# Row selection moved from beside the expert gathers to behind the routing's counts, in a graph network with experts

### Which function is being tuned?

```python
x = x + _L0_gnn_ref(_layernorm(x), src, dst, ...)     # edge network, 1250 nodes, 21250 edges
x = x + _L0_ffn_ref(_layernorm(x)[None], ...)[0]      # 16 experts, top 1, capacity 93
x = x + _L1_gnn_ref(_layernorm(x), edge_index, ...)   # two graph convolutions
x = x + _L1_ffn_ref(_layernorm(x)[None], ...)[0]      # 16 experts, top 2

def _L0_ffn_ref(x, switch_w, switch_b, expert_w, expert_b):
    ...
    routes = jnp.argmax(probs, axis=-1)
    pos = jnp.take_along_axis(jnp.cumsum(oh, axis=0), routes[:, None], axis=1)[:, 0] - 1
    keep = pos < capacity
    buf = jnp.zeros((E, capacity, D)).at[routes, pos].set(xf)
    y = jnp.einsum('ecd,efd->ecf', buf, expert_w) + expert_b[:, None, :]
    gathered = y[routes, jnp.minimum(pos, capacity - 1)]
    out = jnp.where(keep[:, None], gathered, xf) * route_probs[:, None]

def _gcn_conv(x, W, b, src, dst, n):
    h = x @ W
    deg = jnp.zeros((n,), x.dtype).at[dst].add(1.0)
    dis = jax.lax.rsqrt(jnp.maximum(deg, 1.0))
    msg = h[src] * (dis[src] * dis[dst])[:, None]
    return jax.ops.segment_sum(msg, dst, num_segments=n) + b
```

### What was edited?

The 30 products of the selection, with a wait for both halves of the routing's positions, go to the end of TensorE's part of the routing block, and leave the end of its part of the experts' block. The residual's six VectorE operations leave `lift` and stand in the experts' block, one piece behind the copy of the turned rows in each of the first three experts. The tile `near` moves to the stage of the experts with them.

```diff
@@ def switch(..., dis, rx): first block, TensorE
                 counts(1)
+                pe.wait_ge(S["to_ok"], 2)
+                for q, n in enumerate((500, 500, 250)):
+                    for t in range(NT):
+                        ins = pe.matmul(PS[0:NS, 5 + q, 0:n], P["sel"][:, t, :].bitcast(F32), A[:, t, 500 * q:500 * q + n], start=(t == 0), stop=(t == NT - 1))
+                ins.then_inc(S["sel_mm"], 1)
@@ second block, VectorE
+                def residual(q, n):
+                    step = Steps(dve, S["near_ok"])
+                    step.n = 2 * q
+                    dve.wait_ge(S["sel_mm"], 1)
+                    at = slice(500 * q, 500 * q + n)
+                    step(dve.tensor_copy(near[:, 0:n], PS[0:NS, 5 + q, 0:n]))
+                    step(dve.tensor_tensor(rx[:, at], PS[0:NS, 5 + q, 0:n], near[:, 0:n].bitcast(F32), ALU.subtract))
...
                 for e in range(NX):
                     if e < NX - 1:
                         turned(e + 1)
+                    if e < 3:
+                        residual(e, (500, 500, 250)[e])
                     dve.wait_ge(S["y_mm"], e + 1)
@@ second block, TensorE
                 ins.then_inc(S["deg_mm"], 1)
-                for q, n in enumerate((500, 500, 250)):
-                    for t in range(NT):
-                        ins = pe.matmul(PS[0:NS, 5 + q, 0:n], P["sel"][:, t, :].bitcast(F32), A[:, t, 500 * q:500 * q + n], start=(t == 0), stop=(t == NT - 1))
-                ins.then_inc(S["sel_mm"], 1)
-                pe.wait_ge(S["sel_mm"], 1)
@@ def lift: VectorE
-                def residual(q, n):
...
                     if t + 2 < NT:
                         normal(t + 2)
-                    if t < 3:
-                        residual(t, (500, 500, 250)[t])
                     dve.wait_ge(S["mm"], t + 1)
@@ def lift: TensorE
                 def chosen(t):
-                    if t == 0:
-                        pe.wait_ge(S["near_ok"], 2)
                     pe.wait_ge(S["lo_ok"], t + 1)
```

More of the change, by code:

```diff
@@ L708, in _, with switch @@
                 second_layer(NT - 1)
-def switch(nc, P, A, X, XH, PS, lg, sww, swbb, sw, swb, sw_in, we, win, ew, eb, xb, yb, dis):
+def switch(nc, P, A, X, XH, PS, lg, sww, swbb, sw, swb, sw_in, we, win, ew, eb, xb, yb, dis, rx):
     with Stage(nc, P, "sw", "deg deg_mm sq sq_ok sel_mm near_ok asum dve rev_ok oh_ok cum_mm var_ok std_ok xh_ok turned xs_ok mm lg_ok first_ok st_ok mv_ok sub_ok exp_ok to_ok eb_in xT xT_ok y_mm y_ok g_ok") as st:
@@ L727, in switch @@
         xs = st.sb("xs", [128, 2, KC * TN])
-        dg, dr = st.sb("dg", [TN, NT]), st.sb("dr", [TN, NT])
+        dg, dr, near = st.sb("dg", [TN, NT]), st.sb("dr", [TN, NT]), st.sb("near", [NS, 500], F32R)
         tok, toi, fri = st.sb("tok", [TN, NT]), st.sb("toi", [TN, NT], I32), st.sb("fri", [TN, NT], I32)
@@ L993, in _, with lift @@
                 ins.then_inc(S["deg_mm"], 1)
-                for q, n in enumerate((500, 500, 250)):
-                    for t in range(NT):
-                        ins = pe.matmul(PS[0:NS, 5 + q, 0:n], P["sel"][:, t, :].bitcast(F32), A[:, t, 500 * q:500 * q + n], start=(t == 0), stop=(t == NT - 1))
-                ins.then_inc(S["sel_mm"], 1)
-                pe.wait_ge(S["sel_mm"], 1)
-def lift(nc, P, X, PS, w, dis, hs, hx, rx, loads, w_in):
-    with Stage(nc, P, "p1", "dve var_ok std_ok xn_ok turned xs_ok mm hi_ok lo_ok sel_mm near_ok hx_ok") as st:
+def lift(nc, P, X, PS, w, dis, hs, hx, loads, w_in):
+    with Stage(nc, P, "p1", "dve var_ok std_ok xn_ok turned xs_ok mm hi_ok lo_ok sel_mm hx_ok") as st:
         S = st.S
@@ L1007, in lift @@
         xn, xs = st.sb("xn", [TN, 3, D]), st.sb("xs", [128, 2, KC * TN])
-        near = st.sb("near", [NS, 500], F32R)
         with st.block() as block:
@@ L1647, in program @@
             with sb("XH0", [TN, NT, D]) as XH, sb("lg0", [TN, NT, NX]) as lg, sb("sww", [128, KC, NX]) as sww, sb("swbb", [TN, NX]) as swbb:
-                switch(nc, P, A, X, XH, PS, lg, sww, swbb, sw, swb, sw_in, we, win, ew, eb, xb0, yb0, dis)
+                switch(nc, P, A, X, XH, PS, lg, sww, swbb, sw, swb, sw_in, we, win, ew, eb, xb0, yb0, dis, rx)
             experts.close()
@@ L1654, in program @@
                 hs = first.enter_context(sb("hs", [TN, 2, NT, D], F32R, "right"))
-                lift(nc, P, X, PS, g1w, dis, hs, hx, rx, ((g1w[:, :, :], g1, g1_in), (g2w[:, :, :], g2, g_in),
+                lift(nc, P, X, PS, g1w, dis, hs, hx, ((g1w[:, :, :], g1, g1_in), (g2w[:, :, :], g2, g_in),
                                                       (g1br[:, :], g1b.broadcast_to([TN, D]), g_in), (g2br[:, :], g2b.broadcast_to([TN, D]), g_in)), g1_in)
```

### What did one profiled run look like?

The page is one execution under the profiler, slowest core; times in us unless marked ns, Lnnn a source line. Parts: engine busy times, 40 slices in busy tenths (PEclk is TensorE's granted clock), DMA queues, the critical chain, the costliest instruction groups (busy, mean ns, idle before and its releaser), DMA issues. The chain is left out here.

```text
span 1120.7 us, 13038 instructions
## 1 busy us (share of the span) xinstructions
PE 806.3 (72%) x3455; PEld 573.4 (51%) x3456; DVE 564.6 (50%) x1326; ACT 218.0 (19%) x470; POOL 473.8 (42%) x429
## 2 busy tenths in 40 slices
PE   3534467621787777877777399798999799289994
PEld 2423356511455555554666144344666577279971
DVE  7874444413688888885364232642333237622222
ACT  3342122100122222222432000011211233111110
POOL 1677777775878777875102730403000003500000
PEclk9665555555899889899555599999999899579997
DMA  9222233234644555541741594412600304556502
GB/s 232 80 103 100 103 108 108 106 109 134 162 136 130 138 135 142 140 125 32 282 161 32 150 365 155 146 40 108 230 0 1 151 1 164 160 207 253 178 11 91
DMA packets 75777, 146.01 MB, mean 130 GB/s; under 512 B 17765, under 2 KB 43223, under 8 KB 72541
## 3 DMA queue, kind: packets, MB, share of 16 engines
q1 hardware_dynamic: 47289, 81.93, 22.6%
q0 software_dynamic: 22656, 44.21, 12.8%
q10 hardware_dynamic: 5748, 18.96, 5.0%
HBM read 94.97 MB, written 50.04 MB: 129 GB/s over the span
## 5 line engine op out<-in xcount | busy, mean ns | idle before, releaser
L185 POOL DMA_INDIRECT work<-hv_dram,we x176 | 207.6, 1180 | 62.1 <-issue 53.3
L179 POOL DMA_INDIRECT rec_dram<-we,posI x168 | 171.3, 1020 | 77.8 <-issue 41.1
L502 PE MATMUL PS<-we 128*125 128x500 bf16 x528 | 136.1, 370 | 71.7 <-DVE we L424 46.3
L502 PEld LDWEIGHTS PS<-we 128*125 128x125 bf16 x528 | 77.8, 150 | 114.8 <-DVE we L424 48.0
L506 PE MATMUL PS<-we 128*125 128x257 f32 x352 | 117.4, 418 | 25.3 <-DVE we L437 25.1
L471 PE MATMUL PS<-work 128*128 128x128 f32 x336 | 76.3, 409 | 58.7 <-DVE work L319 46.9
L471 PEld LDWEIGHTS PS<-work 128*128 128x128 f32 x336 | 71.0, 313 | 69.3 <-DVE work L319 54.0
L424 DVE TENSOR_SCALAR we<-iota_h,we 128x1250 bf16<-128x1250 f16 x176 | 93.5, 593 | 0.0
L506 PEld LDWEIGHTS PS<-we 128*125 128x125 f32 x352 | 57.8, 206 | 48.2 <-issue 33.5
L988 PE MATMUL PS<-we,sw_xbT 128*96 128x512 f32 x128 | 59.9, 613 | 0.1
L325 DVE TENSOR_TENSOR work<-PS,b2r 128x512 f32<-128x512 f32 x42 | 28.7, 684 | 60.2 <-PE PS L471 59.9
(11 more groups left out here) (365 smaller groups left out, 1364.4 us busy)
## 6 DMA issues: line engine op xcount, KB each, us to landing
we<-rec_dram SPq DMA_DIRECT2D x176, 130.0 KB, 2.1
we<-expert_w_d SPq DMA_DIRECT2D x16, 1024.0 KB, 12.3
xb<-zt SPq DMA_DIRECT2D x1, 9216.0 KB, 26.7
A<-xb SPq DMA_DIRECT2D x36, 256.0 KB, 3.2
mix_w<-w_d ACTq DMA_DIRECT2D x4, 2048.0 KB, 7.9
w1a<-w_d SPq DMA_DIRECT2D x1, 4096.0 KB, 13.5
A<-w_d SPq DMA_DIRECT2D x1, 4096.0 KB, 15.1
xb<-zt SPq DMA_DIRECT2D x1, 3072.0 KB, 10.9
```

The lines of the kernel that those rows point to most:

```text
L179: pool.indirect_dma_start(out=rec_dram, out_offset=bass.IndirectOffsetOnAxis(ap=posI[:, k:k + 1], axis=0), in_=pl[:, g % 4, j, :], in_offs ...
L185: pool.indirect_dma_start(out=G[:, g % RG, j, :], out_offset=None, in_=hv_dram, in_offset=bass.IndirectOffsetOnAxis(ap=rec[:, g % RG, j, R ...
L502: pe.matmul(PS[0:TN, q3, 0:n3], oB[:, g % 4, j, 0:TN], oD[:, g % 2, j, 500 * q3:500 * q3 + n3], start=False, stop=True, skip_group_check=True)
```

### What were the times without the change?

| what | value |
|---|---|
| time, median of 3 runs (lowest, highest) | 1124.82 us (1118.64, 1129.76) |
| profiled execution: its own time, its span | 1122.46 us, 1120.7 us |
| PE (TensorE) busy | 806.3 us (72%) |
| DVE (VectorE) busy | 564.6 us (50%) |
| POOL (GpSimd) busy | 473.8 us (42%) |
| ACT (ScalarE) busy | 218.0 us (19%) |
| expert products, L988, 128 instructions | 59.9 us busy, 613 ns mean by the page, 0.1 us idle before them |
| lift products, L1092, 80 instructions | 37.9 us busy, 0.7 us idle before them, for the load of g1w |
| stretch 640 to 699 us | PE busy 59.00 us, granted clock 1.00, DMA share 0.73, 251 GB/s |
| stretch 618 to 633 us | PE busy 0.00 us, granted clock 0.50 |
| residual in the lift, L1034 and L1036 | 0.67 and 0.68 us for 500 columns, 0.41 and 0.41 us for 250 |

### What was expected?

The prediction took TensorE to bound the experts, whose start waits for the routing block's end. A delay of 8.1 us less 3.3 us won back gave +4.8 us, so 1130 us, with a range of 1122 to 1137.

### Faster or slower?

Change in run time: +0.49%.

| | before | changed |
|---|---|---|
| median, 20 runs each | 1122.76 us (1118.53 to 1129.76) | 1129.18 us (1125.01 to 1134.2) |
| ratio, 95% interval | | 1.0049 (1.0032 to 1.0066) |
| profiled execution: its own time, its span | 1122.46 us, 1120.7 us | 1127.8 us, 1126.0 us |
| PE busy | 806.3 us | 803.9 us |
| DVE busy | 564.6 us | 564.6 us |

The change costs about half a per cent: some 5.5 us by the ratio, 6.4 us by the two medians. The same work is done, so what matters is where on the time axis things stand. The second token positions, the last cast to `sw_toi`, are written at 612.99 us in the trace of before and at 613.78 in that of the changed kernel; this offset of 0.79 us comes from the stages ahead of the change. In what follows a position with a plus sign is counted from the start of this cast, so that traces can be compared.

A forecast was written before the change was run, and what follows sets the result against it.

The forecast's parts named there:

- Nothing to win beside the gathers: End of the experts' stage: moving 21.18 us of selection away wins nothing; its last matmul ends at 720.18, VectorE's statistics about 723.
- The block waits for the selection, 8 us: Routing block's end: selection ends at 637.7, so the row loads go out about 8 us later (637.9 for 629.8).
- The clock holds through the gap: Between selection and experts: TensorE idles 3.6 us, yet the experts start at 2.4 GHz and win back 3.3 us.
- The prediction's other case: Gap ahead of the experts: if the clock falls there, the change costs +8 us.
- The way to no loss that the prediction held possible: Routing's end: block released while queued matmuls run, clock rises sooner, experts start near 636, lift gains 1 to 2 us: 1123 us.
- The sum: Routing's end through the experts: 8.1 us of delay less 3.3 us won back, +4.8 us.
- The first term: Routing block's end to the experts' start: a delay of 8.1 us.
- the gain from the clock: Start of the experts: running at 2.4 GHz from the start wins back 3.3 us.
- The residuals: Six VectorE operations (3.5 us) win nothing by leaving the lift; among the experts, 1.4 us each fit into 2.6 us of waiting.

### Why was the prediction right in its sum and wrong in two of its terms?

**The main cause, shown.** Moving the selection of 66 rows behind the routing's counts puts 22.7 us of TensorE work into a block whose own work is over 16.8 us after the second token positions (the last cast to `sw_toi`, from which positions with a plus sign are counted). The block ends for all engines together, so the loads of the experts' rows, which need nothing of the selection, went out 6.4 us later (+23.2 for +16.8), and TensorE then idled 3.2 us for them. With the row loads issued ahead of the block's end, and the selection still in its new place, the kernel took 1123.08 us, ratio 0.9996 (0.9976 to 1.0016), where the change itself has 1.0049 (1.0032 to 1.0066). With 500 of the 1250 columns moved, which fit into the wait, the ratio was 1.0002 (0.9983 to 1.0021); with 1000 in the block and 250 beside the row loads, 1.0019 (1.0004 to 1.0033).

**Nothing to win beside the gathers.** This step held. The selection ended at 720.2 us there, 2.5 us before the end of VectorE's statistics. With nine tenths of it left out of its old place the kernel took 1123.23 us beside 1123.03 us before, ratio 1.0001 (0.9982 to 1.0019).

**The block waits for the selection, 8 us.** The mechanism held, the size was too large. The forecast let the clock rise 6.5 us after the selection began, as it had in the first expert before. It rose after 3.1 us, so the selection took 22.7 us and not 24.4, and the row loads were 6.4 us late and not 8.1. In the one profiled execution that was kept of the changed kernel and of each of five variants, the clock rose 3.1 to 5.8 us after the start of the same products, so this term alone moves by more than 1 us from trace to trace. The Trainium skill, "TensorE: Matmul & The Clock Gate", section "What's actually happening", says that the number of products at the low clock differs from run to run of one kernel; the spread of 3.1 to 5.8 us here is in keeping with it, though it is one of different kernels.

**The clock holds through the gap.** This step failed. The prediction read that the clock was still granted in full 3.8 us after TensorE had stopped ahead of the lift, and took the 3.6 us gap as safe. The gap was 3.2 us, yet the clock went down at about 641.0 us, 4.3 us after the selection's end and with TensorE at work again for a microsecond. It came back at 644.4. The experts therefore won back 1.2 us and not 3.3. With products that filled the gap the clock stayed up and the experts took 60.96 us for 62.53, so the fall cost 1.6 us. Even without it the gain over the 63.73 us of before is 2.8 us, not 3.3. The prediction's other case, +8 us if the clock falls, gave the whole gain away; the low clock lasted 3.4 us here and not 6.5. The Trainium skill, same page, section "HAM oscillation — how this bites in real kernels", tells of DMA waits between groups of matmuls after which the next group starts slow. This trace agrees in part: with a wait of 3.2 us the next group ran slow, but it started at the full clock, and the fall came 1.0 us into it.

**The way to no loss that the prediction held possible.** It needed the block to be released while TensorE's queued products still ran, and a sooner rise of the clock. The clock did rise sooner; the block was not released, as the row loads went out 0.3 us after the last product's end.

**The sum.** The prediction had 8.1 - 3.3 = +4.8 us at the end of the experts; the traces have 6.44 - 0.43 - 1.20 = +4.81. The first term was 1.7 us too large, the gain from the clock 2.1 us too large, and the first rows landed 0.4 us sooner after their loads than before, which was in no term; these errors cancelled. That the sum is hit to the tenth is luck; the sign and the mechanism of the first term are not. The absolute time is luck in part too: 1130 us was 4.8 us on top of the three-run median of 1124.82 us, and on top of the 1122.76 us of twenty runs the same sum gives 1127.6, where 1129.18 was measured. The prediction put nothing behind the experts, and the traces have 1.7 us more there.

**The residuals.** The prediction had them cost nothing among the experts and win nothing in the lift. With them back in the lift and the selection alone moved the ratio was 1.0066 (1.0041 to 1.0091), no better than with them moved, and the experts took 62.65 us without them and 62.53 us with them. So they are not the loss. A smaller effect is not excluded, as follows.

**What stays open.** Between the end of the experts and the third turn in the lift the changed trace has 1.7 us more. Half lies ahead of the first lift product, where VectorE waits 8.7 us in all for the gathers and waited 7.9 before, and half in a later rise of the clock. This stretch follows the place of the residuals and not that of the selection: it took 36.3 to 36.6 us in the four traces with the residuals in the lift (the kernel before, and the variants with the selection alone moved, with nine tenths of it left out and with 500 columns moved), and 37.2 to 38.3 us in the four with the residuals among the experts. There is one trace of each kernel, no mechanism is shown, and the whole times do not resolve it, so whether moving the residuals costs a microsecond here remains open. The 1.2 us by which the experts still end later with early row loads are below what the times resolve.

### What carries over to other kernels?

Work that fills an engine's idle time inside a block may lengthen the block: its price is then not the engine's time, but the delay of everything queued behind the end of the block. Compare the work's length, at the clock which the engine will have there, with the time until the last other engine of the block is done. If it is longer, leave the work where it was, or issue the next block's loads ahead of the block's end, with waits of their own for what the end of the block had guarded: here the landing of the scattered rows, and VectorE's update, which reads the buffer that the rows are loaded into. Before moving anything, price it in its old place by leaving it out.

### What did the runs show of the hardware that was not expected?

The granted clock fell although TensorE had resumed: idle from 636.7 to 640.0 us, busy from then on, clock down at about 641.0 us. In the kernel before, TensorE idle from 720.2 us was granted 1.00 until about 725.0, as its row shows (0.76 as the mean of 724 to 726):

```profile
724.00:726.00 2.00, 0.56 (x3) 0.56 (x4) 1.85 (x7) 0.00 (x0) 0.00 (x0) 0.76 0.90 250
```

Counted from the last product of the selection, the fall came after 4.3 us in the changed kernel, after 5.2 us with the residuals back in the lift (again with TensorE already at work), after 4.6 us with 500 columns moved, and after 4.9 us in the kernel before. Behind the degrees, the small products of one column that follow the last expert, it came 0.0 to 3.1 us after the last of them in the changed kernel and the four variants where TensorE stops there. The delay of the rise under the same products was 3.1 to 5.8 us. None of these can be carried from one place in a kernel to another as a constant.

The end of a block followed TensorE's last product by 0.3 us: row loads at 637.02 us, last product's end at 636.74, and likewise in the three variants in which TensorE was last. A block end that followed the dispatch of queued products, which the prediction held possible, shows in no trace here. The Trainium skill, "PSUM — Partial Sum Buffer", section "Engine vs sequencer instructions", says that a drain waits until its engine is fully idle. The 0.3 us are in keeping with such a wait; that the end of this block is a drain is not shown.
